# A three-stage graph and mixture kernel: shared normalisation, an earlier weight product, and statistics ahead of the weight sums

### What is the reference?

```python
x = x + graph_attention_8_heads(layernorm(x), adj)      # stage one (gnn0)
x = x + slice_attention_ffn(layernorm(x))               # ffn0
x = x + graph_attention_1_head(layernorm(x), adj)       # stage two (gnn1)
x = x + top2_of_8_experts(layernorm(x))                 # moe
# every graph attention begins so, with a_src and a_dst folded into the weights:
v  = layernorm(x) @ W                                   # projection
s, d = layernorm(x) @ (W a_src), layernorm(x) @ (W a_dst)
e = leaky_relu(s_i + d_j, 0.2)                          # as products of exponentials: the factors
x_out = softmax(e + log-prior, masked by adj) @ v
# the ffn works with folded weights, made from the inputs during stage one:
WXS = (W_slice @ (W_x - last column)) / temperature     # the weight product, 8 heads of 128 x 64
hi = bfloat16(w); lo = bfloat16(w - hi)                 # the weight splits of in_w and out_w
```

### What does the change do?

- `project_arriving`: of each round's four tiles ACT normalises two and DVE two. DVE makes the statistics of the next 16 tiles in four parts between its rounds, and ACT takes the next square root at the end of each fourth round.
- The DVE masks of the second block now stand in the first, ahead of the first statistics; the difference of weights (`vector_first`) follows DVE's last round there, and the 16 products of the weight product stand on PE ahead of its last two rounds of transposes, in another PSUM bank. The second block keeps only the split of their sum (`vector_sums`), at its start.
- ACT splits one chunk of the ffn weights in the second block and the other three at the start of `factors`.
- `factors` has POOL clear the tile Kp, where DVE did it.
- `project` (stage two) works out mean and deviation ahead of the weight sums that wait for loads.

```diff
--- before.py
+++ after.py
@@ -186,8 +186,8 @@
 
         @block.vector
         def _(dve):
+            ln_vector(C, dve, s_var, s_std)
             load.vector(dve)
-            ln_vector(C, dve, s_var, s_std)
 
             def norm(q, r):
                 wait(dve, s_tr, q - 1)
...
@@ -249,14 +249,20 @@
         @block.vector
         def _(dve):
             load.vector(dve)
-            for c in range(B // CB):
+
+            def parts(c):
+                return (C["LT6"][:, k * B + c * CB:k * B + (c + 1) * CB] for k in range(3))
+
+            def stats(c, i):
+                if i % 2 == 0:
+                    dve.wait_ge(C["s_x"][2 * c + i // 2], 16)
+                for b in range(c * CB + 4 * i, c * CB + 4 * i + 4):
+                    dve.bn_stats(C["ST"][:, b * 6:b * 6 + 6], C["xs"](b))
+
+            def variance(c):
                 q = slice(c * CB, (c + 1) * CB)
-                dif, var, std = (C["LT6"][:, k * B + c * CB:k * B + (c + 1) * CB] for k in range(3))
-                MU, RS = C["MU"][:, q], C["RS"][:, q]
-                for h in range(2):
-                    dve.wait_ge(C["s_x"][2 * c + h], 16)
-                    for b in range(c * CB + 8 * h, c * CB + 8 * h + 8):
-                        dve.bn_stats(C["ST"][:, b * 6:b * 6 + 6], C["xs"](b))
+                dif, var, std = parts(c)
+                MU = C["MU"][:, q]
                 dve.drain()
                 dve.tensor_tensor(MU, st[:, q, 1], st[:, q, 4], ALU.add)
                 dve.tensor_tensor(dif, st[:, q, 1], st[:, q, 4], ALU.subtract)
@@ -267,10 +273,34 @@
                 dve.tensor_scalar(var, var, 1.0 / P, 1e-5, ALU.mult, ALU.add)
                 dve.drain()
                 dve.scalar_tensor_tensor(var, dif, 0.25, var, ALU.mult, ALU.add).then_inc(s_var, 1)
+
+            def scales(c):
+                q = slice(c * CB, (c + 1) * CB)
+                dif, var, std = parts(c)
                 dve.wait_ge(s_std, c + 1)
-                dve.reciprocal(RS, std)
+                dve.reciprocal(C["RS"][:, q], std)
                 dve.drain()
-                dve.scalar_tensor_tensor(NM[:, q], MU, -1.0, RS, ALU.mult, ALU.mult).then_inc(s_ln, 1)
+                dve.scalar_tensor_tensor(NM[:, q], C["MU"][:, q], -1.0, C["RS"][:, q],
+                                         ALU.mult, ALU.mult).then_inc(s_ln, 1)
+
+            for i in range(CQ):
+                stats(0, i)
+            variance(0)
+            scales(0)
+            for c in range(B // CB):
+                for i in range(CQ):
+                    q = c * CQ + i
+                    if c + 1 < B // CB:
+                        stats(c + 1, i)
+                        if i == CQ - 1:
+                            variance(c + 1)
+                    wait(dve, s_tr, q - 1)
+                    for j in (2, 3):
+                        last = normalise(C, dve, xn[:, q % 2, j, :], q * 4 + j)
+                    last.then_inc(s_xv, 1)
+                if c + 1 < B // CB:
+                    scales(c + 1)
+            load.vector_end(dve)
 
         @block.scalar
         def _(act):
@@ -283,21 +313,26 @@
                 act.wait_ge(s_pr, q + 1)
                 act.copy(VS[:, q * 4 * wcols:(q + 1) * 4 * wcols].rearrange("p (k n) -> p k n", k=2),
                          PS[:, 2 + 2 * (q % 2):4 + 2 * (q % 2), 0:2 * wcols]).then_inc(s_vs, 1)
+            def root(c):
+                w = slice(2 * B + c * CB, 2 * B + (c + 1) * CB)
+                act.wait_ge(s_var, c + 1)
+                act.activation(C["LT6"][:, w], C["LT6"][:, B + c * CB:B + (c + 1) * CB], ACT.Sqrt).then_inc(s_std, 1)
+
             for q in range(NQ + 2):
                 if q < NQ:
                     c = q // CQ
+                    if q == 0:
+                        root(0)
                     if q % CQ == 0:
-                        w = slice(2 * B + c * CB, 2 * B + (c + 1) * CB)
-                        act.wait_ge(s_var, c + 1)
-                        act.activation(C["LT6"][:, w], C["LT6"][:, B + c * CB:B + (c + 1) * CB],
-                                       ACT.Sqrt).then_inc(s_std, 1)
                         act.wait_ge(s_ln, c + 1)
                     wait(act, s_tr, q - 1)
-                    for j in range(4):
+                    for j in (0, 1):
                         b = q * 4 + j
                         last = act.activation(xn[:, q % 2, j, :], C["xs"](b), ACT.Identity,
                                               bias=NM[:, b:b + 1], scale=C["RS"][:, b:b + 1])
                     last.then_inc(s_xn, 1)
+                    if q % CQ == CQ - 1 and q + 1 < NQ:
+                        root(c + 1)
                 if 1 <= q < NQ + 1:
                     evac_t(q - 1)
                 if q >= 2:
@@ -309,8 +344,11 @@
             pe.wait_ge(s_w, load.count)
             wait(pe, s_wz, load.zcount)
             for q in range(NQ + 1):
+                if q == NQ - 2:
+                    load.tensor(pe)
                 if q < NQ:
                     pe.wait_ge(s_xn, q + 1)
+                    pe.wait_ge(s_xv, q + 1)
                     wait(pe, s_xnT, q - 1)
                     for j in range(4):
                         last = pe.transpose(PS[:, q % 2, j * P:(j + 1) * P], xn[:, q % 2, j, :], C["IDF"][:, :])
@@ -325,7 +363,7 @@
                     last.then_inc(s_pr, 1)
 
 
-def factors(C, tag, ctx, S, Dd, NH, cf, bf, KT, beside=lambda dve, k: None):
+def factors(C, tag, ctx, S, Dd, NH, cf, bf, KT, beside=lambda dve, k: None, beside_act=lambda act: None):
 
 
 
@@ -346,12 +384,16 @@
     KpV = Kp[:, :].rearrange("p (q t r) -> p q t r", t=4, r=32)
     s_c, s_t, s_m, s_bc, s_e, s_k, s_kp, s_kt = (sem(tag + x) for x in
                                                ("fc", "ft", "fm", "fbc", "fe", "fk", "fkp", "fkt"))
+    s_kz = sem(tag + "fkz")
     psb = PS[:, 4:8, :].rearrange("p k n -> p (k n)").bitcast(BF16)
     with nc.Block() as block:
+        @block.gpsimd
+        def _(pool):
+            pool.memset(Kp[:, :], 0.0).then_inc(s_kz, 1)
+
         @block.vector
         def _(dve):
             dve.memset(ones[:, :], 1.0)
-            dve.memset(Kp[:, :], 0.0)
             dve.tensor_copy(dc[:, :].rearrange("p (b h) -> p b h", h=NH), Dd).then_inc(s_c, 1)
             beside(dve, 0)
             dve.wait_ge(s_t, 1)
@@ -374,6 +416,7 @@
             dve.wait_ge(s_k, 1)
             kk = Kf[:, :].rearrange("p (q r) -> p q r", q=NQ)
             wq = n // NQ
+            dve.wait_ge(s_kz, 1)
             dve.tensor_copy(KpV[:, :, 0, 0:wq], kk)
             dve.drain()
             dve.tensor_tensor(kk, kk, KpV[:, :, 0, 0:wq], ALU.subtract)
@@ -390,6 +433,7 @@
 
         @block.scalar
         def _(act):
+            beside_act(act)
             act.wait_ge(s_e, 1)
             act.activation(cf, dc[:, :], ACT.Exp, scale=0.8)
             act.activation(bf, dc[:, :], ACT.Exp, scale=0.2)
@@ -500,27 +544,31 @@
         PS = self.C["PS"]
         pe.wait_ge(self.s_wx, 1)
         for h in range(HF):
-            o = PS[:, 2, h * G:(h + 1) * G]
+            o = PS[:, 6, h * G:(h + 1) * G]
             pe.matmul(o, self.WxC[:, h * P:(h + 1) * P], self.WsT[:, :], start=True, stop=False)
             last = pe.matmul(o, self.e127[:, :], self.bsl[:, :], start=False, stop=True)
         last.then_inc(self.s_p0, 1)
 
-    def vector_first(self, dve):
+    def vector_masks(self, dve):
         F, IDF = self.C["F"], self.C["IDF"]
-        S8, IDM, OBP, ONB, ON1, rt = (F[k] for k in ("S8", "IDM", "OBP", "ONB", "ON1", "rt"))
-        for r in range(2):
-            q = slice(64 * r, 64 * r + 64)
-            dve.tensor_copy(IDM[q, :], IDF[q, 64 * r:64 * r + 64])
+        S8, IDM, OBP, ONB, ON1 = (F[k] for k in ("S8", "IDM", "OBP", "ONB", "ON1"))
         dve.memset(OBP[:, :], 0.0)
         dve.memset(ONB[:, :], 1.0)
         dve.memset(ON1[:, :], 1.0)
         dve.memset(self.e127[:, :], 0.0)
+        dve.wait_ge(self.C["s_const"], 32)
+        for r in range(2):
+            q = slice(64 * r, 64 * r + 64)
+            dve.tensor_copy(IDM[q, :], IDF[q, 64 * r:64 * r + 64])
         dve.tensor_tensor(S8[:, :], IDF[:, 0:8], IDF[:, 32:40], ALU.add)
         dve.drain()
         dve.memset(self.e127[:, P - 1:P], 1.0)
         for k in range(2, KC):
             dve.tensor_tensor(S8[:, :], S8[:, :], IDF[:, 32 * k:32 * k + 8], ALU.add)
             dve.drain()
+
+    def vector_first(self, dve):
+        rt = self.C["F"]["rt"]
         dve.wait_ge(self.s_w, 112)
         wx, wc = (a[:, :].rearrange("p (h d) -> p h d", d=P) for a in (self.WxR, self.WxC))
         dve.tensor_tensor(wc[:, :, 0:P - 1], wx[:, :, 0:P - 1],
@@ -530,25 +578,29 @@
         dve.tensor_scalar(rt[:, :], rt[:, :], 1e-6, None, ALU.max)
         dve.drain()
         dve.reciprocal(rt[:, :], rt[:, :])
+        dve.drain()
+
+    def vector_sums(self, dve):
+        F, PS = self.C["F"], self.C["PS"]
+        WXh, WXl = F["WXh"], F["WXl"]
+        dve.wait_ge(self.s_p0, 1)
```

(54 more changed lines are left out.)

### What does the profiler show before the change?

One profiled execution on the slowest core, in us unless ns is written; L12 is line 12 of the kernel. 1 busy time (PEld: TensorE's weight loads), 2 busy tenths in 40 slices (PEclk: granted clock), 3 DMA queues, 4 the chain that ended last, 5 costly groups with the idle time before them and its releaser, 6 DMA issues. The chain is left out here.

```text
span 1845.6 us, 40780 instructions
## 1 busy us (share of the span) xinstructions
PE 1308.2 (71%) x13381; PEld 929.0 (50%) x13382; DVE 1102.5 (60%) x2651; ACT 925.4 (50%) x1992; POOL 896.7 (49%) x986
## 2 busy tenths in 40 slices
PE   4588867978888788887888879777710003999980
PEld 4467644445454454544545445366710002999970
DVE  4568865656746667466574666356862222777764
ACT  6557755454545545455445554335712222767650
POOL 0078853651825618256182461602207774777770
PEclk9689988999999999999999999886755556999995
DMA  7096000000000000000000000020001112444439
GB/s 228 1 139 71 0 0 1 1 1 2 1 2 1 1 1 1 2 1 1 2 1 2 1 2 2 1 114 1 0 2 52 52 53 76 141 137 138 138 96 273
DMA packets 105970, 80.16 MB, mean 43 GB/s; under 512 B 10909, under 2 KB 100649, under 8 KB 105207
## 3 DMA queue, kind: packets, MB, share of 16 engines
q1 hardware_dynamic: 88694, 57.42, 13.4%
q0 software_dynamic: 8704, 16.93, 2.6%
q10 hardware_dynamic: 8448, 4.20, 0.8%
HBM read 33.66 MB, written 31.74 MB: 35 GB/s over the span
## 5 line engine op out<-in xcount | busy, mean ns | idle before, releaser
L2276 POOL DMA_INDIRECT moe_outs<-t_f_yo,t_f_XR x144 | 173.9, 1208 | 77.9 <-issue 56.5
L1456 POOL TENSOR_TENSOR t_b_sw<-t_b_E,t_b_rZ 128x512 f32<-128x512 f32 x64 | 69.9, 1092 | 288.5 <-DVE t_b_rZ L1225 282.6
L2123 POOL DMA_INDIRECT moe_rows<-t_d_XR,t_d_pos x128 | 123.7, 966 | 74.8 <-issue 40.3
L2185 PE MATMUL PS<-t_IDB,t_f_XR 128*128 128x128 bf16 x288 | 28.3, 222 | 185.0 <-DMA t_f_XR<-moe_rows 184.2
L1462 POOL TENSOR_TENSOR t_b_swb<-t_b_sw,t_b_swb 128x512 bf16<-128x512 f32 x64 | 77.0, 1203 | 93.6 <-ACT t_b_swb L1557 90.5
L2200 PE MATMUL PS<-t_f_xT,t_d_wall 128*128 128x256 bf16 x432 | 118.8, 275 | 1.9 <-issue 1.8
L2201 PE MATMUL PS<-t_f_xT,t_d_wall 128*128 128x256 bf16 x432 | 118.3, 274 | 0.0
L2202 PE MATMUL PS<-t_f_xT,t_d_wall 128*128 128x256 bf16 x432 | 118.2, 274 | 0.0
L1004 PE MATMUL PS<-t_b_sth,t_b_winh 128*128 128x512 bf16 x288 | 113.2, 393 | 0.0
L2185 PEld LDWEIGHTS PS<-t_IDB,t_f_XR 128*128 128x128 bf16 x288 | 19.3, 99 | 186.2 <-DMA t_f_XR<-moe_rows 186.1
L1005 PE MATMUL PS<-t_b_stl,t_b_winh 128*128 128x512 bf16 x288 | 112.2, 390 | 0.0
(11 more groups left out here) (398 smaller groups left out, 4628.8 us busy)
## 6 DMA issues: line engine op xcount, KB each, us to landing
t_f_wt<-t_d_wall SPq DMA_DIRECT2D x72, 192.0 KB
moe_rows<-t_a_fill SPq DMA_DIRECT2D x1, 9360.0 KB, 76.3
t_f_XR<-moe_rows SPq DMA_DIRECT2D x72, 130.0 KB, 2.3
t_g_y<-moe_outs SPq DMA_DIRECT2D x32, 256.0 KB, 6.1
t_X<-in_x SPq DMA_DIRECT2D x8, 512.0 KB, 7.2
out_x<-t_X ACTq DMA_DIRECT2D x16, 256.0 KB, 6.0
t_d_w<-in_dw SPq DMA_DIRECT2D x1, 3072.0 KB, 15.6
t_b_WinT<-in_bWin SPq DMA_DIRECT2D x1, 2336.0 KB, 9.6
```

The lines of the kernel that those rows point to most:

```text
L2123: pool.indirect_dma_start(XS, bass.IndirectOffsetOnAxis(pos[:, k, b:b + 1], 0), XR[:, r, k, j, :], None).then_inc(s_sc[r], 16)
L2276: pool.indirect_dma_start(YS, bass.IndirectOffsetOnAxis(XR[:, r, j, P:P + 1].bitcast(I32), 0), yo[:, r, j, :], None, bounds_check=2 * C["B ...
```

### What happened to the run time?

New time over old: 0.994, so faster.

The kernel after the change takes 1844.86 us (median of 20 runs, 1835.42 to 1858.89), the kernel before 1860.12 us (20 runs, 1846.33 to 1878.96). The ratio is 0.994, with a 95% interval of 0.9915 to 0.9964, so the change takes off 6.7 to 15.8 us, 11 us at the ratio itself. The profiled execution has a span of 1833.6 us where it was 1845.6 us.

What follows compares the result with a forecast made beforehand. ScalarE was taken to set the pace of stage one's projection, and savings of stretches ending in barriers to add up: 4 + 8.5 + 1.8 + 2.4 = 16.7 us, giving 1846 us, with a range of 1837 to 1854.

Steps and rivals of the forecast that it cites:

- A round shrinks from 2.55 to 1.9 us, 10 us off the projection.: Projection of stage one: half of ScalarE's normalising goes to VectorE, rounds of 2.55 us become about 1.9, 10 us off.
- The product costs 5 us at full clock, and 1 us of wait.: Projection of stage one: the weight product moved in takes 5 us at clock 1.00, the weight difference 1 us more.
- The second block loses 8.5 us, as VectorE no longer waits for the product and three splits leave.: Second block: without VectorE's wait of 6.4 us and split of 1.9 us, it ends near 65.7 instead of 74.2 us.
- Each clear of Kp takes 0.9 us off VectorE's chain.: Factors of both stages: each Kp clear of 0.9 us leaves VectorE's chain, twice, 1.8 us saved.
- Stage two gains 2.4 us.: Start of stage two: 2.4 us of statistics move into the wait for loads.
- The strongest way to slower, at 1869 us: Projection and attention loop: rounds no shorter than 2.55 us, product 11 us at half clock, lower clock longer; slower 0.01.

### Why was the prediction right, and where two of its terms missed?

The forecast was 1846 us in a range of 1837 to 1854 us, and the kernel takes 1844.86 us. The gain read from the touched stretches is smaller than the forecast sum, 11.0 us instead of 16.7 us. The ratio of 0.994 agrees with 11 us; the medians lie 15 us apart. The forecast started from a time before of 1862.12 us, and 11.0 us off that would be 1851 us, in the range but 5 us from the forecast. So that 1844.86 us came within 1 us of it is luck, from the spread of the runs.

The main cause of the measured gain: ScalarE, which set the pace of the projection, normalises half as many tiles, and the second block no longer ends on the weight product and on three of ScalarE's weight splits. Both had to leave it. Up to the start of the factors the kernel before took 74.56 us and the changed one 64.38 us. With all four tiles on ScalarE again it took 70.83 us, and the ratio to before went from 0.994 to 0.9998 (0.9968 to 1.0029). With all four splits back in the second block, that block took 5.2 us more. With the weight product back in the second block the start of the factors came at 60.79 us; there the projection alone was 12.6 us shorter than before. So the shorter rounds carry most of the gain, and up to the factors the product's move on top of them costs 3.6 us: it lets the splits' move count, but takes more from the projection than that.

Point by point:

- *A round shrinks from 2.55 to 1.9 us, 10 us off the projection.* Right in mechanism, a little small. Most rounds came to 1.79 us, and with the product out of the way the projection took 45.58 us where it was 58.22 us: 12.6 us off. VectorE took 0.29 us per tile, where the forecast had 0.27 us, and had them to spare.
- *The product costs 5 us at full clock, and 1 us of wait.* This term was mis-sized. It measured 11.0 us in all, the difference of two traces: 7.8 us of product, 0.9 us of TensorE's wait for the weight difference, and about 2.1 us more in the last two rounds. At full clock the sixteen pairs of 0.36 us would have been 5.8 us. The step that failed was to carry the clock of the neighbouring rounds, 1.00, into the product. The clock fell 2.9 us into it, with TensorE busy for 7.79 of 7.80 us. With the difference made earlier, and so no wait ahead, it fell too, 4.7 us in; with all normalising on ScalarE, 4.0 us in (from 49.49 to 53.46 us). In two more traces with the same projection it fell 1.6 and 2.5 us in. The last two rounds then took 7.6 us at half clock instead of the 5.5 us that they took without a product ahead of them. The two errors in the projection, 2.6 us too little for the rounds and 5 us too little for the product, partly cancel: 1.62 us were gained there where 4 us were forecast.
- On this the Trainium skill, in "TensorE: Matmul & The Clock Gate", section "What's actually happening", says that the clock follows how busy TensorE has been of late. The trace differs as far as its busy time goes: the clock fell in a stretch in which TensorE's records left no gap. The measurement decides.
- *The second block loses 8.5 us, as VectorE no longer waits for the product and three splits leave.* Right: 8.56 us. With the three splits put back the block took 12.96 us instead of 7.78 us, so 5.2 us of it hang on them; without their move ScalarE would have set the end as soon as TensorE no longer did. In the factors they cost nothing: that block took 18.50 us without them and 18.51 us with them.
- *Each clear of Kp takes 0.9 us off VectorE's chain.* Wrong in sign: the factors of stage one grew by 0.50 us and those of stage two by 0.72 us, of which 0.47 us each are from the clear. The other 0.25 us in stage two are a pair of TensorE matmuls that took 0.69 us instead of 0.43 us, the pace of the lower clock; they did so with the clear back on VectorE too. GpSimd clears the tile in 1.80 us, and the copy with which VectorE opens its chain started beside it and took 1.90 us instead of 0.36 us, ending 0.28 us after GpSimd. With the clear back on VectorE the copy took 0.36 us and each block was 0.47 us shorter. In stage two a copy of 64 columns was held in the same way, 1.67 us instead of 0.13 us, with no weight split anywhere near it, and ended 0.05 us after the clear. The step that failed was to count only the instruction that leaves, and not what it then runs beside.
- The Trainium skill, "SBUF — State Buffer", section "SBUF: two separate sides", says that VectorE and GpSimd share a pair of ports as an exclusive lock, that a VectorE operation in a two-port mode needs it, as an f32 copy within SBUF does, and that whoever starts first holds it for the whole instruction. By that rule, the trace agrees: the copy starts 0.18 us behind the clear and ends 0.28 us after it. In "VectorE: DVE Perf Modes", section "Zero memsets can be issued as uint32 (trn2)", it says that a clear costs by the element and that VectorE can clear a bfloat16 tile as half as many uint32. The two rows fit a cost by the element: 0.91 us for 128 x 1024 uint32 on VectorE, 1.80 us for 128 x 2048 bfloat16 on GpSimd.
- *Stage two gains 2.4 us.* Right in kind, 2.07 us: the whole chain of 2.3 us is under the loads, but the weight sums behind them started 0.15 us later in the stretch, and took 2.29 us up to the next instruction where they took 2.11 us, with a gap of 0.42 us after their first instruction for which the trace shows no releaser.
- *The strongest way to slower, at 1869 us: the rounds stay at 2.55 us, the product runs at half clock (11 us), and the attention loop starts at a lower clock for longer.* Only the second came true, and in part: the product took 7.8 us. The attention loop was no longer than before, 166.1 us against 168.8 us. The 1869 us are also more than the terms give: no gain from the rounds, 12 us for product and wait, and the other savings as forecast make 1861.4 us, and nothing prices the 8 us left for the attention loop.

What stays open: which property of the product's matmuls (64 columns, 64 rows or one row, f32) lets the clock fall was not separated, nor what sets the moment of the fall. That the kernel with the product back is faster than the changed one is shown by its trace only up to the factors, 3.6 us. At the end of the attention loop the two are level, 248.91 and 248.97 us, and the timed runs, 1845.65 and 1844.86 us, with ratios to before of 0.9937 and 0.9940, cannot tell 0.2% apart.

### What carries over to other kernels?

Two moves that each fit alone can compete for the same idle time: work put on an engine that waits 0.8 us in each round is partly free only as long as the rounds stay long (the product cost 5.2 us in long rounds and 11.0 us in short ones), so price it against the rounds as they will be. A move between blocks is worth what the next slowest engine of the old block allows, so look for the second and third to finish. And an instruction handed from VectorE to GpSimd is free only if VectorE's next memory-to-memory copy does not start beside it (here it took 1.90 us instead of 0.36 us). Before a difference of 1 or 2 us between two traces is given to an edit, look how far the same stretch varies where its code is the same: the projection here ended between 56.1 and 57.4 us.

### What did the runs show of the hardware?

- The granted clock of TensorE can fall from 2.4 to 1.2 GHz while its records show no gap: in the weight product at 1.6, 2.5 and 2.9 us from its start in three traces of the same code, 4.0 us with longer rounds ahead, and 4.7 us with no wait ahead. A pair of its matmuls then takes 0.61 us instead of 0.36 us from start to start.
- A VectorE copy of f32 within on-chip memory that starts 0.18 us behind a GpSimd clear of 1.80 us takes 1.90 us for 512 columns and 1.67 us for 64: in both the copy's end follows the clear's, by 0.28 and 0.05 us. A VectorE clear of the tile ones, 0.17 us, that started 0.10 us after GpSimd's was not held.
- The ffn stage, the same code in all kernels, took 958.9 to 982.6 us in seven traces, a spread of more than twice the whole gain of this change. The attention loop took 166.1 to 171.3 us.
